# Moving the stores of the staged sums from SyncE's DMA queue to ScalarE's, one stage behind their eviction

### What is the reference?

```python
def _gat(inp, adj_mask, W, a):
    h = jnp.matmul(inp, W)
    f1 = jnp.matmul(h, a[:F_, 0])
    f2 = jnp.matmul(h, a[F_:, 0])
    e = jax.nn.leaky_relu(f1[:, :, None] + f2[:, None, :], ALPHA)
    if adj_mask is not None:
        e = jnp.where(adj_mask[None, :, :] > 0, e, NEG_INF)
    att = jax.nn.softmax(e, axis=2)
    return jax.nn.elu(jnp.einsum('bij,bjf->bif', att, h))

out = jax.nn.relu(jnp.matmul(x, mlp1_w) + mlp1_b)
residual = out
out = _gat(jax.nn.relu(out), None, W_fc, a_fc)        # no mask: sums over sorted rows
out = jax.nn.elu(out) + residual
out = jax.nn.relu(jnp.matmul(out, mlp2_w) + mlp2_b)
residual = out
out = _gat(jax.nn.relu(out), adj, W_hand, a_hand)     # masked
out = jax.nn.elu(out) + residual
x = _layernorm(x + jax.nn.relu(out), axis=-1)
```

### What was edited?

The sixteen stores of a batch leave SyncE's program and enter ScalarE's. Their waits (the gathers of the batches before, the zero rows, the eviction's own count) and their semaphores stay as they are. Each store stands behind the next eviction or a later piece of ScalarE's work; the last `v` store of a batch stands right behind its eviction, at the end of the loop body.

```diff
@@ SyncE
-            def store_u(b, s):
-                ...
-                gathered(w, b)
-                w.wait_ge(S["st_zero"], 32)
-                w.wait_ge(S["u_out"], NT * b + s + 1)
-                sp.dma_start(tab[1 + s * P:1 + (s + 1) * P, 0:R], stag[:, 0, s % 2, :]).then_inc(S[f"st_u{s % 2}"], 16)
-            def store_v(b, s):
-                ...
             def body(i):
                 store_out(i, 3)
-                store_v(i + 2, 6)
-                store_v(i + 2, 7)
-                store_u(i + 2, 7)
                 load_x(i + 3, 3)
...
                 load_sorted(i + 3, 3)
-                store_u(i + 3, 0)
                 load_sorted(i + 3, 4)
-                store_v(i + 3, 0)
-                store_v(i + 3, 1)
                 store_out(i + 1, 2)
-                store_u(i + 3, 1)
-                store_v(i + 3, 2)
-                ...
-                store_u(i + 3, 6)
@@ ScalarE
+            def store_u(b, s):
+                if b not in live:
+                    return
+                gathered(w, b)
+                w.wait_ge(S["st_zero"], 32)
+                w.wait_ge(S["u_out"], NT * b + s + 1)
+                act.dma_start(tab[1 + s * P:1 + (s + 1) * P, 0:R], stag[:, 0, s % 2, :]).then_inc(S[f"st_u{s % 2}"], 16)
+            def store_v(b, s):
+                ...
             def body(i):
                 u_evac(i + 2, 7)
                 h1_evac(i + 3, 1)
+                store_u(i + 2, 7)
                 attend(i + 1, 0)
...
                 u_evac(i + 3, 1)
                 v_evac(i + 3, 1)
+                store_u(i + 3, 1)
                 u_high(i + 3, 3)
+                store_v(i + 3, 1)
                 h2_evac(i + 2, 2)
                 u_evac(i + 3, 2)
                 v_evac(i + 3, 2)
+                store_u(i + 3, 2)
                 u_high(i + 3, 4)
+                store_v(i + 3, 2)
                 u_evac(i + 3, 3)
                 h2_evac(i + 2, 3)
+                store_u(i + 3, 3)
                 v_evac(i + 3, 3)
                 u_high(i + 3, 5)
+                store_v(i + 3, 3)
...
                 v_evac(i + 3, 7)
...
             for i in range(-4, B):
                 body(i)
+                store_v(i + 3, 7)
```

More of the change, by code:

```diff
@@ L201, in load_sorted @@
                 sp.dma_start(rows[:, k, :], rows_d[k * P:(k + 1) * P, :]).then_inc(S[f"ld_row{k}"], 16)
-            def store_u(b, s):
-                if b not in live:
-                    return
-                gathered(w, b)
-                w.wait_ge(S["st_zero"], 32)
-                w.wait_ge(S["u_out"], NT * b + s + 1)
-                sp.dma_start(tab[1 + s * P:1 + (s + 1) * P, 0:R], stag[:, 0, s % 2, :]).then_inc(S[f"st_u{s % 2}"], 16)
-            def store_v(b, s):
[L212 to L218, removed]
             def load_res(b, c):
@@ L1057, in v_evac @@
                 act.activation(halves(stag[:, 1, s % 2, :]), pair[2][:, :, 0:C], ACT.Copy).then_inc(S["v_out"], 1)
+            def store_u(b, s):
[6 more added lines that the diff above has]
+            def store_v(b, s):
+                if b not in live:
+                    return
+                k = NT - 1 - s
+                gathered(w, b)
+                w.wait_ge(S["st_zero"], 32)
+                w.wait_ge(S["v_out"], NT * b + s + 1)
+                act.dma_start(tab[k * P:(k + 1) * P, R:2 * R], stag[:, 1, s % 2, :]).then_inc(S[f"st_v{s % 2}"], 16)
             def exp1(b, t):
@@ L1214, in body @@
                 v_evac(i + 3, 0)
+                store_u(i + 3, 0)
                 h2_evac(i + 2, 0)
+                store_v(i + 3, 0)
                 u_high(i + 3, 2)
@@ L1231, in body @@
                 h2_evac(i + 2, 5)
+                store_u(i + 3, 4)
                 v_evac(i + 3, 4)
                 u_high(i + 3, 6)
+                store_v(i + 3, 4)
                 u_evac(i + 3, 5)
                 v_evac(i + 3, 5)
+                store_u(i + 3, 5)
                 h2_evac(i + 2, 6)
+                store_v(i + 3, 5)
                 h2_evac(i + 2, 7)
@@ L1240, in body @@
                 v_evac(i + 3, 6)
+                store_u(i + 3, 6)
                 o1_high(i + 4, 1)
+                store_v(i + 3, 6)
                 h1_evac(i + 4, 0)
```

### What does the profiler show before the change?

The page is one execution under the profiler, slowest core; times in us unless marked ns, Lnnn a source line. Parts: engine busy times, 40 slices in busy tenths (PEclk is TensorE's granted clock), DMA queues, the critical chain, the costliest instruction groups (busy, mean ns, idle before and its releaser), DMA issues.

```text
span 1985.8 us, 37792 instructions
## 1 busy us (share of the span) xinstructions
PE 1849.9 (93%) x12736; PEld 1715.1 (86%) x12736; DVE 1567.7 (79%) x3435; ACT 1439.3 (72%) x2657; POOL 376.5 (19%) x442
## 2 busy tenths in 40 slices
PE   5697999999999999999999999999999999998865
PEld 4596999989898999989899998989999898987754
DVE  5264887979788897888889797888979788887855
ACT  1475777878787787878777787877777787776733
POOL 0111121122222112221211212121121212221100
PEclk8898999999999999999999999999999999988989
DMA  5262516153452615344251525435162543515201
GB/s 175 83 201 102 187 62 212 60 187 123 149 173 72 209 57 202 103 161 160 91 195 62 205 91 170 151 107 193 63 209 75 180 139 122 188 55 203 65 21 32
DMA packets 123331, 263.04 MB, mean 132 GB/s; under 512 B 13826, under 2 KB 30978, under 8 KB 123140
## 3 DMA queue, kind: packets, MB, share of 16 engines
q1 hardware_dynamic: 94468, 159.17, 23.8%
q0 software_dynamic: 28672, 101.47, 15.0%
HBM read 142.35 MB, written 118.23 MB: 131 GB/s over the span
## 4 chain that ended last, share of the span: by engine, by line
PE 55%; ACT 23%; issue 9%; DVE 8%; DMA 3%; POOL 1%; SPq 1%; ACTq 0%; POOLq 0%; DVEq 0%
PE pair L472 13%; PE pair L315 7%; PE pair L362 6%; PE pair L364 5%; PE pair L435 5%; PE pair L297 4%; PE pair L299 4%; PE pair L298 4%; PE pair L459 3%; ACT signs L1029 3%; ACT share L1067 2%; ACT eb L1132 2%; ACT share L1070 2%; ACT eb L1134 2%; DVE xb L596 2%
## 5 line engine op out<-in xcount | busy, mean ns | idle before, releaser
L472 PE MATMUL pair<-h,pt 128*128 128x256 f32 x2048 | 470.5, 383 | 0.0
L472 PEld LDWEIGHTS pair<-h,pt 128*128 128x128 f32 x2048 | 382.8, 192 | 50.3
L297 PE MATMUL pair<-wfh,o1h 128*128 128x258 f32 x1024 | 309.7, 302 | 8.9 <-DVE o1f L605 8.3
L298 PE MATMUL pair<-wfl,o1h 128*128 128x258 f32 x1024 | 290.6, 284 | 0.0
L299 PE MATMUL pair<-wfh,o1l 128*128 128x258 f32 x1024 | 290.0, 283 | 0.0
L315 PE MATMUL pair<-xf,w1f 128*128 128x256 f32 x1024 | 251.1, 390 | 15.6 <-DMA xf<-in_xT 12.9
L1284 POOL DMA_INDIRECT got<-sums,idx x128 | 148.1, 1157 | 513.1 <-DMA sums<-share 289.3
L315 PEld LDWEIGHTS pair<-xf,w1f 128*128 128x128 f32 x1024 | 188.9, 194 | 38.1 <-issue 16.3
L297 PEld LDWEIGHTS pair<-wfh,o1h 128*128 128x128 f32 x1024 | 194.1, 190 | 12.7 <-issue 9.8
L1115 ACT ACTIVATE xm<-xm,mn 128x1024 f32<-128x1024 f32 x128 | 146.7, 1146 | 72.8 <-DVE mn L753 72.8
L298 PEld LDWEIGHTS pair<-wfl,o1h 128*128 128x128 f32 x1024 | 195.1, 191 | 1.6
(11 more groups left out here) (132 smaller groups left out, 4641.8 us busy)
## 6 DMA issues: line engine op xcount, KB each, us to landing
sums<-share SPq DMA_DIRECT2D x256, 258.0 KB, 2.2
rows<-sorted_rows SPq DMA_DIRECT2D x128, 258.0 KB, 3.9
xf<-in_xT SPq DMA_DIRECT2D x64, 256.0 KB, 3.5
vb<-in_x SPq DMA_DIRECT2D x64, 256.0 KB, 3.1
out<-vb SPq DMA_DIRECT2D x64, 256.0 KB, 2.4
sorted_rows<-rows,idx POOLq DMA_INDIRECT x128, 2.8
got<-sums,idx POOLq DMA_INDIRECT x128, 5.1
got<-in_adj SPq DMA_DIRECT2D x3, 512.0 KB, 10.9
```

The source lines that it names most:

```text
L297: nc.tensor.matmul(dst, ah_, bh_, start=start, stop=False)
L298: nc.tensor.matmul(dst, ah_, bl_, start=False, stop=False)
L472: mm = nc.tensor.matmul(bank[7][:, 0:O], pt[:, s, (c % 4) * P:(c % 4 + 1) * P], h2[:, c, 0:O], start=c == 0, stop=c == NT - 1)
```

### How long did it take before?

| | before |
|---|---|
| time, median of 3 runs | 1987.82 us (1986.98 to 1988.26) |
| profiled execution, own time | 1987.56 us |
| its span in the trace | 1985.8 us |
| TensorE matmul busy | 1849.9 us, 93% |
| VectorE busy | 1567.7 us, 79% |
| ScalarE busy | 1439.3 us, 72% |
| GpSimd busy | 376.5 us, 19% |
| chain that ended last, by engine | PE 55%, ACT 23%, issue 9%, DVE 8%, DMA 3% |
| stores of the sums | 256 issues on SyncE's queue, 258 KB each, 2.2 us to landing |

### Did it help?

The kernel needs nearly the same time, 0.33% more.

The kernel after the change takes 1993.49 us (median; 1985.68 to 1995.95) against 1986.97 us before: a ratio of 1.0033, 95% interval 1.0026 to 1.0041, so about 6.5 us slower. The two profiled executions, 1994.04 and 1987.56 us, differ by the same amount. Two of the twenty executions after the change took 1985.68 and 1987.68 us, like the kernel before, and the other eighteen 1991.89 us or more; no trace of those two was kept.

A forecast was written before the change was run, and what follows sets the result against it. TensorE was taken to bound the running sums, as long as ScalarE's evictions arrive in time. Most issue time was to disappear, leaving 1987.8 + 2.4, about 1990 us; range 1983 to 2012 us.

The forecast's parts named there:

- the case held likeliest: Whole kernel: time within 0.2% of before, chance 0.46, against slower by over 0.2% 0.38 and faster 0.16.
- TensorE sets the pace of the sums: Running sums, about 23 us a batch: TensorE busy 23.00 of 23.00 us, ScalarE 18.02; TensorE paces if evictions arrive in time.
- An issue runs while an activation runs: ScalarE's 256 issues: 16 x 0.53 = 8.5 us a batch, most hidden in idle 0.67 us or under the 0.73 us scaling.
- The strongest counter-case of the forecast: Issue behind the scaling does not overlap: 0.24 us a stage, some 7 stages, 16 batches: 27 us, to 2015 us.
- 0.15 us a batch lost, 2.4 us in all: Some stages and the batch's end on ScalarE: allowed loss of about 0.15 us a batch, 16 x 0.15 = 2.4 us.
- A loss at the batch's end: Batch's end on ScalarE: last v store waits for its own eviction; part of the allowed 0.15 us a batch.
- At most 4.1 us to be won: Evictions waiting for a store: 2.4 + 1.7 = 4.1 us in four waits, whole run; gain no more than 0.2%.
- SyncE's freed loads: Loads freed on SyncE: with the stores' waits, would have to count for faster; at most 4 us, 1984 us; faster 0.16.

### Why the prediction held in its range, and which term it sized wrongly

The measured cause: with the change as it is, two of a batch's sixteen stores, those of the sums from above (u) in stages 3 and 4 of eight, stand on ScalarE between a short eviction of another batch's projection and the eviction of the sums from below (v), which TensorE waits for. In stage 4 the issue pushes the v eviction back 0.39 us, TensorE waits for it, and 0.33 to 0.39 us a batch are lost: over fifteen batches 5.0 to 5.9 of the 6.5 us by which the kernel is slower (1993.49 against 1986.97 us). With only these two stores moved behind the v eviction, the kernel took 1986.47 us against 1986.10 us before (ratio 1.0002), so the whole loss goes with them, though the rest of the 6.5 us is not placed in the traces. The measured time lies in the range of 1983 to 2012 us, which is wide beside a change of 6.5 us and proves little; the case held likeliest, a change within 0.2%, is not the one that came.

- **TensorE sets the pace of the sums, and ScalarE matters only where an eviction comes late.** Right. TensorE's weight loads waited 18 times, 6.0 us in all, for a v eviction; before it was 3 times and 1.3 us. The 4.7 us more are most of the loss.
- **An issue runs while an activation runs, so most of the estimated 8.5 us a batch disappear.** Right. The v store behind the scaling is issued 0.21 us after the scaling starts, takes 0.33 us, and the next eviction starts 0.64 us after the scaling, against 0.63 us before. With six of the stores placed under longer work all 256 issues together cost nothing that could be measured (ratio 1.0001). The strongest counter-case of the forecast, no overlap and 2015 us (outside its own range), did not come.
- **0.15 us a batch lost, 2.4 us in all.** This is the term that was mis-sized. The loss was 0.33 to 0.39 us a batch, and stage 4 alone accounts for it. The term was read from another stage, in which the u store falls into idle time and the v store under a scaling of 0.73 us, with a margin of 0.29 us between the u eviction and its matmul. In stages 3 and 4 the order is another: the u store comes behind the projection's eviction, which runs only 0.38 us, and the store must first wait for the u eviction to end. The margin that counts there is that of the v eviction, read at the weight load that waits for it. In stage 4 there was none: the load started 0.05 us after the eviction's end before the change, and 0.05 us after it with the change, 0.38 us later in the stage. In stage 3 the v eviction is as late, but four matmuls of the projection stand ahead of the ones that need it, and nothing is lost (3.68 us from its u eviction to the next, before and after).
- **A loss at the batch's end, where the last v store waits for its own eviction.** Wrong: the delay is there, 16 waits of 8.9 us in all, but off the path. With the last two stores of a batch moved and nothing else, the kernel stayed slow (ratio 1.0036, 1.0023 to 1.0050).
- **At most 4.1 us to be won from evictions that wait for stores.** Those waits did go from the trace, and about 2 us of them had been on the path: 13 batches took 1489.96 us before and 1487.90 us with the two u stores moved. In the whole time no gain shows (ratio 1.0002, 0.9993 to 1.0011, room for at most 0.07%); in these two traces the end of the run is 1.7 us longer, for a reason that stays open.
- **SyncE's freed loads do not matter.** Right: with SyncE waiting for every eviction at its old places the loss stayed (ratio 1.0032).

The end of the run, behind ScalarE's last copy of the f2 row (one copy a batch), did mislead for a while: there the traces before and after drift apart by 4 us, which looked like the larger half of the loss. But with only the last batch's stores on ScalarE the time was not told from that of before (ratio 1.0005, 0.9994 to 1.0016), with only the other fifteen there it was 1990.84 us against 1985.87 us, and in both traces the end of the run is as long as after the change (223.8 and 224.4 us, against 224.0). Two single traces can drift apart by 4 us at one place while the medians of the runs agree.

### What carries over to other kernels?

An issue on a computing engine delays the next instruction unless the one just ahead of it in program order runs longer than the issue with its wait (here about 0.45 us from the issue's start to the next start, and 0.66 us from the start of the instruction ahead where the store first had to wait). That delay costs time only where another engine needs the next instruction at once: with the two stores moved, ScalarE still stood idle 13.3 us in all behind stores, ahead of other evictions, and the time was that of before (ratio 1.0002). So place each issue behind a long neighbouring instruction, never between a short one and an eviction that another engine needs next. And read the margin in every stage of an unrolled pattern, for every consumer, at the instruction that carries the wait (here TensorE's weight load): two stages of eight had another order, and one of them set the loss.

### What did the runs show of the hardware?

ScalarE's sequencer goes on while the datapath works, and can even issue a store ahead of an activation's start: with the u store behind the v eviction in program order, its issue starts at 1122.01 us and the v eviction at 1122.05 us. But the sequencer is held by the issue: when the store comes first, the v eviction starts 0.45 us after the issue's start (1124.21 to 1124.66 us), of which 0.33 us are the issue. The Trainium skill, "Perfetto Trace Analysis", section "DMA Instruction — HWDGE (DVE, Sync)", says that the sequencer is free for its next instruction only once the descriptors are generated; this trace agrees: the v eviction starts 0.12 us after the issue's end (1124.21 + 0.33 = 1124.54 us).

The other queue did not make the stores faster: 2.2 us to landing from either. The Trainium skill, "DMA: Bandwidth & Descriptors", section "Issuing engines are not separate DMA queues", says that issuing from several engines saves only the time to initiate the DMA; the trace agrees on the landing, and the time that SyncE saved did not show: with the two u stores moved the ratio to before was 1.0002.
